# Attention's layer norm spread over FFN 1 and the attention loop, stages joined without barriers, Q's other half copied by DMA

**Trace summary.** The page is one execution under the profiler, slowest core; times in us unless marked ns, Lnnn a source line. Parts: engine busy times, 40 slices in busy tenths (PEclk is TensorE's granted clock), DMA queues, the critical chain, the costliest instruction groups (busy, mean ns, idle before and its releaser), DMA issues.

```text
span 3476.1 us, 45988 instructions; the slowest of 8 cores (3448.3 to 3476.1 us)
## 1 busy us (share of the span) xinstructions
PE 2507.2 (72%) x15792; PEld 1157.4 (33%) x15792; DVE 1900.9 (55%) x1884; ACT 1942.2 (56%) x2869; POOL 1272.9 (37%) x654
## 2 busy tenths in 40 slices
PE   5646876788768867556449999923667665699996
PEld 2212332333323323222114444401444442244443
DVE  3277997999899998888142000055455454410000
ACT  2366986688668878888036455311454442463542
POOL 1266985788668886777140000000000002200000
PEclk9768998899889989776769999966988997799998
DMA  5665655521331226333612222140001013122223
GB/s 142 139 96 85 114 123 126 133 77 52 99 110 53 60 65 189 112 100 104 200 41 67 76 79 76 55 81 0 1 1 25 13 19 61 37 66 76 77 77 128
DMA packets 117011, 281.56 MB, mean 81 GB/s; under 512 B 15072, under 2 KB 23728, under 8 KB 112944
## 3 DMA queue, kind: packets, MB, share of 16 engines
q1 hardware_dynamic: 107904, 233.22, 21.9%
q0 software_dynamic: 8880, 45.40, 9.3%
HBM read 301.86 MB, written 51.45 MB: 102 GB/s over the span
## 4 chain that ended last, share of the span: by engine, by line
PE 47%; DVE 18%; ACT 16%; issue 10%; DMA 6%; POOL 1%; SPq 1%; DVEq 0%; ACTq 0%; POOLq 0%
PE ps L1394 13%; PE ps L1423 13%; DVE X L1005 9%; ACT AR L971 6%; PE ps L1534 4%; PE ps L1063 3%; PE ps L648 3%; ACT AR L1564 3%; DVE AR L358 2%; PE ps L850 2%; PE ps L982 1%; ACT L971 1%; DMA X<-w 1%; PE ps L746 1%; PE ps L1709 1%
## 5 line engine op out<-in xcount | busy, mean ns | idle before, releaser
L1005 DVE TENSOR_TENSOR_SCAN X<-AR,ps 128x512 bf16<-128x512 f32 x1024 | 1208.9, 1244 | 117.3 <-PE ps L982 70.6
L1020 POOL TENSOR_TENSOR AR<-X 128x2048 bf16<-128x2048 bf16 x256 | 1040.3, 4064 | 87.8 <-DVE X L1005 84.4
L971 ACT ACTIVATE AR<-AR 128x512 f32<-128x512 f32 x1024 | 654.9, 711 | 6.5 <-DVE X L1005 5.7
L982 PE MATMUL ps<-AR 64*128 64x128 bf16 x4096 | 222.5, 234 | 392.0 <-DVE X L1005 366.7
L1394 PE MATMUL ps<-AR 128*128 128x512 bf16 x2048 | 459.1, 388 | 50.4 <-ACT AR L1287 36.3
L1423 PE MATMUL ps<-AR 128*128 128x512 bf16 x2048 | 442.7, 379 | 0.0
L1444 DVE TENSOR_TENSOR X<-AR,X 128x512 f32<-128x512 f32 x64 | 43.6, 692 | 716.4 <-ACT AR L1437 716.4
L1063 PE MATMUL ps<-AR 128*128 128x512 bf16 x1024 | 325.4, 449 | 4.6 <-POOL AR L1020 4.6
L1534 PE MATMUL ps<-AR 128*128 128x256 bf16 x1536 | 205.2, 292 | 169.1 <-ACT AR L1564 54.7
L982 PEld LDWEIGHTS ps<-AR 64*128 64x128 bf16 x4096 | 134.5, 100 | 566.9 <-issue 565.6
L648 PE MATMUL ps<-X,AR 128*128 128x512 bf16 x1024 | 278.8, 422 | 45.3 <-DMA AR<-ip_bf 26.4
(11 more groups left out here) (148 smaller groups left out, 2662.6 us busy)
## 6 DMA issues: line engine op xcount, KB each, us to landing
X<-w SPq DMA_DIRECT2D x64, 512.0 KB, 3.9
AR<-w1c SPq DMA_DIRECT2D x128, 256.0 KB, 2.7
AR<-w2c SPq DMA_DIRECT2D x128, 256.0 KB, 2.9
AR<-ip_bf SPq DMA_DIRECT2D x112, 256.0 KB, 3.6
AR<-x_fm SPq DMA_DIRECT2D x80, 256.0 KB, 5.5
AR<-op_bf SPq DMA_DIRECT2D x32, 512.0 KB, 5.8
AR<-cdg SPq DMA_DIRECT2D x48, 256.0 KB, 2.9
X<-ip_pk SPq DMA_DIRECT2D x16, 512.0 KB, 3.8
```

Of the source, the lines that this page charges most:

```text
L971: f = lambda e, n=n: e.activation(out=dec[P % 4][:, n, :], in_=dtt[s % 2], func=AF.Exp, scale=av[:, c, 2 * p + n:2 * p + n + 1])
L982: f = lambda e, tb=tb, h=h: e.matmul(self.bank(2 * (P % 2) + h)[:, tb * 128:tb * 128 + 128], vT[s % 2][64 * h:64 * h + 64, tb * 128:tb * 1 ...
L1005: f = lambda e, n=n, init=init: e.tensor_tensor_scan(out=hh[J % 4][:, 2 * (P % 2) + n, :], data0=dec[P % 4][:, n, :], data1=src[:, :, n], ...
L1020: S["hc", J] = tk("gp", lambda e: e.tensor_tensor(out=hc[J % 2], in0=hh[J % 4], in1=cbc[q % 2][:, 4 * j:4 * j + 4, :], op=ALU.mult))
```

**Old kernel.**

| | us |
|---|---|
| median of 3 runs (3471.62 to 3693.55) | 3676.97 |
| the profiled execution: its own time | 3477.64 |
| its span, slowest core | 3476.1 |
| TensorE busy | 2507.2 (72%) |
| VectorE busy | 1900.9 (55%) |
| ScalarE busy | 1942.2 (56%) |
| GpSimd busy | 1272.9 (37%) |

**Reference program.**

```python
x = x + mamba(_layernorm(x))          # in_proj, conv, scan, out_proj
x = x + ffn(_layernorm(x))            # FFN 1
x = x + attn(_layernorm(x))
x = x + ffn(_layernorm(x))            # FFN 2, the same weights

def attn(x):                          # attention inside groups of 64 rows
    Q, K, V = [x @ W.T + b per (s, h, d)]            # h = 16, d = 64
    scores = einsum('nqhd,nkhd->nhqk', Q, K) / sqrt(d)
    return einsum('nhql,nlhd->nqhd', softmax(scores), V).reshape(n, s, e) @ Wo.T + bo

def ffn(x):                           # w1: 4096 x 1024, w2: 1024 x 4096
    h = gelu(x @ (alpha1 * sign(w1)).T + b1)
    return h @ (alpha2 * sign(w2)).T + b2
```

**Modification.**

- The function for attention's layer norm is gone. One function now makes the pieces of a layer norm of 512 tokens. Those of attention's first 1024 tokens run between the W1 blocks of FFN 1's second half, those of the other 1024 inside the attention loop, three pieces a group.
- The first half of each FFN takes the sums of its layer norm with float32 matmuls, in place of GpSimd adds, and the first three W1 blocks do their first 512 tokens before their second.
- Barriers between FFN 1, attention and FFN 2 are replaced by waits for single results. Wq, Wk, Wv, Wo and the mask are cast to bf16 in DRAM during mamba; Wq and Wk are loaded while W2 of FFN 1 runs.
- Q is evicted from PSUM by one instruction over 128 partitions, where four over 64 partitions did it; two DMAs for each unit copy the partition halves crosswise. The score matmuls become twice as many, of 64 x 64.
- The banks for Q, K, V, the transposes, the products and Wo are four that are handed out in turn, where Q, K, V, V's transposes and Wo shared two and the others had one each. Q's blocks come first, then K's, then V's.
- FFN 2 stores each block of 128 x 512 as it is done. An FFN has seven weight buffers and fetches four ahead, where it had eight and five.

```diff
+        for w in ("wq", "wk", "wv"):
+            scratch(w + "c", [128, 8 * D], BF16)
+        scratch("woc", [D, D], BF16)
+        scratch("onehc", [128, 128], BF16)
+        scratch("offmc", [128, 512], BF16)
...
-    def _layernorm(self, t0, tlen, xn_view, o_ln, bb=0, bb2=2, waits=None,
-                   xn_units=None):
...
+        def cast_at_w(w):
+            self.ff_cast[w] = dma("gp", "m_" + w, d[w + "c"], d[w + "pk"])
+        for i, w in enumerate(("wq", "wk", "wv", "wo")):
+            cast_at[24 + 2 * i, 1] = lambda w=w: cast_at_w(w)
+        dma("gp", "m_mask", d["onehc"], d["oneh"])
+        dma("gp", "m_mask", d["offmc"], d["offm"])
...
+    def _ln_pieces(self, S, name, xc, dst, scr, take, drop, ready, used,
+                   sum_on_pe):
...
+        def sums():
+            need("gp", S.get("xsum"), S.get("tmp_used"))
+            for k in range(8):
+                need("gp", *ready(k))
+            t = tk("gp", lambda e: e.tensor_tensor(
+                out=xsum, in0=xc(0), in1=xc(1), op=ALU.add))
...
+        def squares(k0, k1):
+            def main():
+                if k0 == 0:
+                    st["sq"] = take()
+                    if sum_on_pe:
+                        st["mn"] = take()
+                for k in range(k0, k1):
+                    b = k % len(xsq)
+                    need("act", S.get(("xsq", b)), *ready(k))
+                    sq = tk("act", lambda e, k=k, b=b: e.activation(
+                        out=xsq[b], in_=xc(k), func=AF.Square))
+                    if sum_on_pe:
+                        need("pe", *ready(k))
+                        do("pe", lambda e, k=k: e.matmul(
+                            st["mn"][1], self.onesf[:], xc(k),
+                            start=(k == 0), stop=(k == 7)))
+                    need("pe", sq)
+                    S["xsq", b] = tk("pe", lambda e, k=k, b=b: e.matmul(
+                        st["sq"][1], self.onesb[:], xsq[b],
+                        start=(k == 0), stop=(k == 7)))
...
+                p = S["xsq", 7 % len(xsq)]
+                if not sum_on_pe:
+                    st["mn"] = take()
+                    need("pe", st["sum"])
+                    p = tk("pe", lambda e: e.matmul(
+                        st["mn"][1], self.onesf[:], xsum, start=True,
+                        stop=True))
+                    S["xsum"] = p
+                need("ve", p, S.get("ln_used"))
+                m = tk("ve", lambda e: e.tensor_copy(
+                    out=mean, in_=st["mn"][1]))
+                drop(st["mn"][0], m)
...
+                drop(st["sq"][0], t)
+                need("act", t)
...
+                st["rstd"] = tk("act", lambda e: e.activation(
+                    out=rstd, in_=rstd, func=AF.Exp, scale=-0.5))
+            return main
+        def apply(k):
+            def main():
+                b = k % len(tmp)
+                need("ve", st["rstd"], S.get(("tmp", b)), S.get("xsum"),
+                     *used)
+                t = tk("ve", lambda e: e.tensor_tensor(
+                    out=tmp[b], in0=xc(k), in1=mean, op=ALU.subtract))
+                need("ve", t)
+                a0, a1 = tmp[b], rstd
+                o = dst(k)
+                if len(o.shape) == 4:
+                    a0 = a0.rearrange("p (w u m) -> p w u m", u=16, m=16)
+                    a1 = a1.rearrange("p (w u m) -> p w u m", u=16, m=16)
+                t = tk("ve", lambda e: e.tensor_tensor(
+                    out=o, in0=a0, in1=a1, op=ALU.mult))
+                S["tmp", b] = S["tmp_used"] = S["ln_used"] = t
+                S[name] = t
+            return main
+        return (([] if sum_on_pe else [sums])
+                + [squares(0, 4), squares(4, 8)]
+                + [apply(k) for k in range(8)])
...
+        hact = alloc([128, 32, TH], BF16)
+        NW, AHEAD = 7, 4
+        wu = [alloc([128, 8, 128], BF16) for _ in range(NW)]
...
+        def half_pieces(h, on_pe):
             out = []
             for ch in range(2):
                 t0 = h * TH + ch * 512
...
+                out += self._ln_pieces(
+                    S, ("xn", h, ch),
+                    lambda k, t0=t0: self.Xv[:, k, t0:t0 + 512],
+                    lambda k, h=h, ch=ch: xn[h % 2][:, k, ch * 512:
+                                                    ch * 512 + 512],
+                    scr, ln_take, ln_drop,
+                    lambda k, h=h: (S.get(("x", h, k)) or begin["x"][k],),
+                    (S.get(("xn_used", h % 2)),), on_pe)
+            return out
+        def attn_pieces():
+            out = []
+            for c in range(2):
+                out += self._ln_pieces(
+                    S, ("xs", c),
+                    lambda k, c=c: self.Xv[:, k, c * 512:c * 512 + 512],
+                    lambda k, c=c: self.xs_view(xs_lo, k, c),
+                    scr, ln_take, ln_drop, lambda k: (S["x", 0, k],), (),
+                    False)
...
+        need("act", *begin["buffers"])
+        need("ve", *begin["buffers"])
+        need("gp", *begin["buffers"])
+        need("pe", *begin["banks"])
+        for piece in half_pieces(0, True):
...
         for h in range(NH2):
-            side = ln_pieces(h + 1) if h + 1 < NH2 else []
+            if h + 1 < NH2:
+                side = half_pieces(h + 1, False)
+            else:
+                side = attn_pieces() if first else []
...
+                need("pe", S["xn", h, ch])
...
+                    p = tk("pe", f) if k == 7 else do("pe", f)
...
+            order = ([(m, ch) for ch in range(2) for m in range(3)]
+                     + [(m, ch) for m in range(3, 32) for ch in range(2)])
+            for m, ch in order:
+                w1_mm(m, ch)
+                if ch == 1 and side:
                     side.pop(0)()
...
+            if first and h == NH2 - 1:
+                self.load_qk(S["xn_used", 0], S["xn_used", 1])
...
+                    xo = self.Xv[:, m, t0:t0 + 512]
+                    S["tmp", b] = tk("ve", lambda e, b=b, xo=xo:
...
+                        out=xo, in0=tmp[b], in1=xo, op=ALU.add))
+                    S["x", h, m] = S["tmp_used"] = S["tmp", b]
+                    if not first:
+                        need("sp", S["tmp", b])
+                        self.stored = dma(
+                            "sp", "f_o",
+                            d["out_fm"][m * 128:(m + 1) * 128, t0:t0 + 512],
+                            xo)
...
+    def load_qk(self, *tokens):
+        self.need("sp", *tokens)
+        for i, w in ((0, "wq"), (1, "wk")):
+            self.need("sp", self.ff_cast[w])
+            self.w_ready[i] = self.dma("sp", f"a_w{i}", self.view(
+                SBASE + i * 16384, BF16, [128, 8192]), self.dram[w + "c"])
...
+        held = [False] * 4
+        freed = [None] * 4
+        last = [0] * 4
+        turn = [0]
+        def take():
+            i = min((b for b in range(4) if not held[b]),
+                    key=lambda b: last[b])
+            turn[0] += 1
+            last[i] = turn[0]
+            held[i] = True
+            need("pe", freed[i])
+            return i, self.bank(4 + i)
+        def drop(i, t):
+            held[i] = False
+            freed[i] = t
+
...
-            if w >= 2:
-                r.wait("act", "c_pe", s_mm[4 * (w - 2) + 3])
+            if i == 0:
+                need("act", p, s_mm.get(4 * (w - 2) + 3), q_sw.get(w - 2))
+                t = tk("act", lambda e: e.activation(
+                    out=qd[b][:, 0, :].rearrange("p (t h) -> p t h", h=64)
+                    [:, :, j * 8:j * 8 + 8], in_=src, func=AF.Identity,
+                    scale=0.125, bias=bq[:, 0, j:j + 1]))
+                q_ev[w] = t
+            else:
...
+        def q_cross(w):
+            b = w % 2
+            need("sp", q_ev[w], s_mm.get(4 * (w - 2) + 3))
...
+                q_sw[w] = dma("sp", f"a_q{b}",
+                              qd[b][64 * h:64 * h + 64, 1, :],
+                              qd[b][64 - 64 * h:128 - 64 * h, 0, :])
...
+            need("pe", q_sw[w], k_ev[w], q_ev[w], s_free.get(g - 2))
+            for c in range(2):
+                for h in range(2):
+                    p0 = 64 * (c ^ h)
+                    do("pe", lambda e, h=h, p0=p0: e.matmul(
+                        self.bank(2 * s + h)[p0:p0 + 64, :],
+                        oneh[64 * h:64 * h + 64, p0:p0 + 64],
+                        offm[64 * h:64 * h + 64, :], start=True,
+                        stop=False))
...
-                for h in range(2):
-                    c = r.op("pe", lambda e, h=h, s=s, i=i, ti=ti, b=b:
-                             e.matmul(
-                        self.bank(2 * s + h)[:, i * 64:i * 64 + 64],
-                        qd[b][64 * h:64 * h + 64, ti, :],
-                        kt[b][64 * h:64 * h + 64, ti, :],
-                        start=False, stop=(i == 7)),
-                        inc="c_pe" if i == 7 and h == 1 else None)
...
         def wo_block(i, m):
```

(213 more changed lines are left out.)

358 lines of the change are left out of this document (99 added, 259 removed).

**Predicted.** TensorE, busy for 313.20 of 467 us, was taken as the attention loop's bound. The terms -150, -75, -50, -22 and +5 sum to -292, from 3476 to about 3185 us; expected 3180, between 3110 and 3270.

**Effect.** Change in run time: -6.4%.

The change makes the kernel faster: it takes 3254.7 to 3267.9 us where the kernel before takes 3471.6 and 3490.7, a ratio of 0.9364 with a 95% interval of 0.9286 to 0.9442.

The account below looks back on a forecast made before the run.

Parts of the forecast that it names:

- Layer norm off the front: Attention's 162 us layer norm runs beside FFN 1's W1 blocks and the attention loop, 12 us kept: -150 us.
- Added matmuls in FFN 1: Part of the 12 us kept for the entry into attention (mask and Wv loads) and for the added matmuls.
- The loop: Attention loop and the 35 us before it: cheaper Q evictions and four banks let matmuls run ahead, -75 us.
- The 35 us: Attention loop: estimated added work of twice the score matmuls and the second layer norm, set against the gain.
- The FFNs' fronts: Layer norm starting each FFN: TensorE sums, no GpSimd adds, W1 starting on 512 tokens save some 25 us each, -50.
- The store: End of the kernel: of the last store's 27 us with idle engines only the last block's remains, -22 us.
- Little elsewhere: Mamba's added casts and the stores beside W2 cost little: +5 us.
- The strongest way to the other side: Crossing DMAs and score matmuls stall 32 groups 10 us each, layer norm separates W1 blocks: 320 us back; slower 0.02.

**Why the prediction came out short.**

The direction was right and the size was not: the sum forecast 292 us off 3476 us, a ratio of 0.916, and the runs show about 220 us and a ratio of 0.9364, whose interval (0.9286 to 0.9442) leaves the forecast out. The time itself, about 3260 us, lies at the upper edge of the range of 3110 to 3270 us.

**The main cause of the gain is the attention loop's evictions, not the layer norm that was to be hidden.** With the second layer norm left out, the loop takes 372.8 us where the whole loop of before took 505.7: 133 us came from Q's eviction by one instruction with a crossing DMA, from the four shared banks, and from the order and the other edits there. Undoing Q's eviction alone gave back 69 us, undoing the banks alone 90 us. That is more than 133 together, so the two overlap, or other edits cost time; the new order and the doubled score matmuls were not undone by themselves. The moved layer norm brought only about 51 us where 150 were forecast, and this is the main reason why the whole fell short: 158 us left attention's front, 23 came back in FFN 1's W1 blocks, and 84 in the loop.

The steps of the prediction, one by one:

- *Layer norm off the front, -150 us.* The front went as told: 164.1 to 6.1 us. The step that failed is the next one, that the first half of this work runs beside W1 blocks and the second beside the loop, because VectorE was busy for only half of it. In the loop the second half cost 84 us, where 35 had been allowed for it and the doubled score matmuls together; issued ahead of the loop, front and loop together were even 9 us shorter. Idle time of VectorE was read as room, but each engine works in its order: the pieces stood ahead of the maximum of the scores and of the evictions of K and V, and TensorE waited 10.4 us for those in one group. With the pieces' strided writes made contiguous (2311 to 692 ns each) 23.2 of 25.9 us came off the loop, so these writes were paid nearly in full, while VectorE was busy for 63% of the stretch. Much of its idle time was no room at all: for about 27 us TensorE and ScalarE passed eight squares of each layer norm to and fro through one buffer, and VectorE waited for the mean. What two buffers would have saved there was not tried.
- *Added matmuls in FFN 1, a part of 12 us.* W1 of its second half took 133.5 us in place of 110.5. TensorE waited in order for squares that stood behind a Gelu on ScalarE. With each square issued one W1 block ahead of its matmul the stretch took 116.4 us, so 17 of the 23 us came of the waits (and of slower matmuls behind them) and about 6 of the added work.
- *The loop, -75 us.* It came to -48.7 us, which is -133 from evictions and banks and +84 from the layer norm. Both terms were mis-sized, in opposite directions. The gain was taken from the waits of the Q, K and V matmuls (116.2 us). Without the layer norm 39 us of them were left, and the matmuls with Wo, which had shared the two banks, waited 13 us in place of 33. The 35 us allowed on the other side were too few for the layer norm alone; the doubled score matmuls cost next to nothing, TensorE being busy with them for 27.6 us in place of 26.9. How the 35 us were worked out is not on record.
- *The FFNs' fronts, -50 us.* They brought 14.5 and 18.3 us. Of what remains 17 us in each are the same waits for squares, in the pieces of the second half's layer norm: one block of lead took them away (172.8 to 155.6, 170.6 to 152.9 us).
- *The store, -22 us.* Right: 25.7 to 5.1 us, with 2.1 us added in FFN 2's other stretches.
- *Little elsewhere, +5 us.* The load of Wq and Wk ahead of W2's blocks cost 7.9 us; this is read from the trace and was not tried by itself. Mamba's 6.6 us are within its scatter, and whether the added casts have a part in it stays open.
- *The strongest way to the other side* named the layer norm pushing W1 blocks apart, which happened (23 us). That Q's DMAs and the small score matmuls stall every group did not: steady groups became 4 us shorter.

**What to carry to other kernels.**

Idle time of an engine is room for other work only if nothing that another engine waits for stands behind that work in its order. Before work is spread into a loop, ask in each engine's order what it will stand ahead of, and price it at its stand-alone time unless nothing that is waited for stands behind it. A producer and a consumer of a piece are best issued one step of the loop apart: that alone took 17 us off each of three stretches of W1. Where the groups of a loop wait for evictions, look at the instructions per eviction and at the number of banks together; either one undone here gave back half or more of what the loop had won (69 and 90 of 133 us).

**What the runs showed of the hardware.**

- An activation over 64 partitions took as long as one over 128 (469 and 472 ns for 256 columns from PSUM).
- VectorE's multiply of 128 x 512 float32 with bf16 output took 692 ns with a contiguous write and 2311 ns with steps of 32 bytes.
- The granted clock of TensorE followed its waits: a mean of 0.73 over the nine groups with layer norm, so part of them at 1.2 GHz, where TensorE waited up to 11 us at a stretch; 0.98 over the groups without, nearly all at 2.4 GHz; and 0.92 over the same nine with the layer norm taken out.
- Twice as many score matmuls of half the size, 64 x 64 in place of 64 x 128 (rows by columns of the array), kept TensorE busy for as long: 1024 of them 14.0 us, where 512 took 13.6.
